# First spans' PSUM pieces evicted by ScalarE, small weights ahead of the angles, two normalised chunks in buffers of their own

### What is the reference?

```python
xn = _layernorm(x)                       # x: (16, 2048, 1024)
# attention, on xn as residual stream h:
h = xn
h = h + global_latent_attn(rmsnorm(h, norm1_w), g_wq, g_kv_down, g_k_up, g_v_up, g_wo)   # causal
h = h + local_gqa_attn(rmsnorm(h, norm2_w), l_wq, l_wk, l_wv, l_wo)                      # window 256
# each: q, k, v by projection (global: k, v from a latent of 256), 16 heads of 64, 4 key heads,
# rope and then an rms norm on q and k, softmax(q k / 8) v, times wo
s = h
g = silu(ffn(xn))                        # 1024 -> 4096 -> 1024, gelu, both weights fake-quantised to 8 bits, with LoRA
out = x + s * g
```

### Which lines change?

Which engine takes a piece out of PSUM is now told by `by_scalar`: besides latents and quantiser corrections, ScalarE takes the turned chunks 4 to 11 of the first sequence, the queries of spans 0 and 1, and keys, values and both turned forms of span 0; VectorE's sum of squares waits for them. All eight chunks of the query weights are cast by ScalarE (before: four, with four on VectorE). On VectorE the latent, key and value weights come ahead of the angles, with a semaphore of their own, so that the latents wait only for these and the queries for the eight. The sines stand behind the first query tile on ScalarE instead of right behind the weights. Normalised chunks 2 and 3 are written to buffers of their own instead of those of chunks 0 and 1.

```diff
--- before.py
+++ after.py
@@ -290,11 +290,11 @@
...
 W1_TICK = DONE[("xt", 0, 3)] + 1
+for _k in range(11):
+    at("ACT" if _k < 8 else "DVE", W1_TICK, "w1", _k)
 at("DVE", W1_TICK, "table", 0)
-for _k in range(11):
-    at("ACT" if _k < 4 else "DVE", W1_TICK, "w1", _k)
 for _k in range(2):
-    at("ACT", W1_TICK, "sines", _k)
+    at("ACT", DONE[("q", 0, 0, 1)] + 1, "sines", _k)
 at("POOL", T0[0], "wo1")
...
@@ -327,17 +327,30 @@
...
     at("SP", X_TICK[_u], "x_turn", _u)
+def by_scalar(pc):
+
+    kind, u = pc[:2]
+    if kind == "xt":
+        return u == 0 and 4 <= pc[2] < 12
+    return kind in ("lat", "cor") or (kind == "q" and u < 2) or (kind in ("kv", "qt", "kt") and u == 0)
+
+
 for pc in SLOT:
     _d = DONE[pc]
+    if by_scalar(pc):
+        at("ACT", _d + 1, *pc)
     if pc[0] in ("lat", "cor"):
-        at("ACT", _d + 1, *pc)
+        pass
     elif pc[0] in ("q", "qt", "kt", "lt", "sc1", "sc2"):
-        at("DVE", _d + 1, *pc)
+        if not by_scalar(pc):
+            at("DVE", _d + 1, *pc)
     elif pc[0] in ("xt", "st"):
-        at("DVE", _d + 1, *pc)
+        if not by_scalar(pc):
+            at("DVE", _d + 1, *pc)
         at("SP", _d + 2, "turn_store", *pc)
     elif pc[0] == "kv":
-        at("DVE", _d + 1, *pc)
+        if not by_scalar(pc):
+            at("DVE", _d + 1, *pc)
         at("DVE", _d + 1, "norm_a", *pc[1:])
...
@@ -446,6 +459,7 @@
...
     wo = take(8192, dims=(8, 1024))
+    x_off = top[0]
     vb = [take(4096, dims=(16, 2, 128))]
...
@@ -490,6 +504,9 @@
...
 
+    top[0] = x_off
+    xt_more = [take(1024) for _ in range(2)]
+
     top[0] = A0
...
@@ -529,7 +546,7 @@
...
 
-    w1_in, w1_set, wo1_in, wo2_in = sems("w1_in", 3), sem("w1_set"), sem("wo1_in"), sem("wo2_in")
+    w1_in, w1_set, kvw_set, wo1_in, wo2_in = sems("w1_in", 3), sem("w1_set"), sem("kvw_set"), sem("wo1_in"), sem("wo2_in")
     w2_in, w2_set, w2_st, wq2_in = sem("w2_in"), sem("w2_set"), sem("w2_st"), sem("wq2_in")
...
@@ -579,6 +596,10 @@
...
         return xb[m % 2], m % 2, (1 if m < 2 else m // 2)
+
+    def normed(m):
+
+        return xt_more[m - 2] if m in (2, 3) else xt[m % 2]
 
...
@@ -636,7 +657,7 @@
...
             if u == 0 and lc == 0:
-                t.wait_ge(w1_set, 11)
+                t.wait_ge(kvw_set, 3)
             free(pc)
...
@@ -649,6 +670,8 @@
...
                 input_in(u)
+                if u == 0:
+                    t.wait_ge(w1_set, 8)
                 if u == 8:
...
@@ -777,7 +800,7 @@
...
                 m = 16 * pc[1] + pc[2]
-                src = xt[m % 2]
+                src = normed(m)
                 t.wait_ge(xn_set, m + 1)
...
@@ -934,6 +957,50 @@
...
                 s_.activation(latf[:, lc, :], bank(fbank(pc)), AF.Copy).then_inc(fl_ev[b], 1)
+            elif kind in ("q", "kv"):
+                n, s, c, m = tile(arg[0], arg[1])
+                pc = (kind,) + arg
+                b = fsem(pc)
+                src = bank(fbank(pc))
+                rcol = r1b[:, m:m + 1]
+                s_.wait_ge(fl_ps[b], fcount(pc) + 1)
+                s_.wait_ge(r1_set, m + 1)
+                if kind == "q":
+                    if n >= 2:
+
+                        s_.wait_ge(nrm_set, n - 1)
+                    s_.activation(qk[n % 2][:, 512 * arg[2]:512 * (arg[2] + 1)], src, AF.Copy,
+                                  scale=rcol).then_inc(fl_ev[b], 1)
+                else:
+                    if arg[1] == 0:
+
+                        for j in range(2):
+                            s_.wait_ge(xn_st[j], 32)
+                    s_.activation(qk[n % 2][:, 1024:1280], src[:, 0:256], AF.Copy, scale=rcol)
+                    s_.activation(vb[0][:, c], src[:, 256:512].rearrange("p (a x) -> p a x", a=2), AF.Copy,
+                                  scale=rcol).then_inc(fl_ev[b], 1)
+            elif kind == "xt":
+                pc = (kind,) + arg
+                b = fsem(pc)
+                c0 = 1024 * fbank(pc)
+                j = turn_no(pc)
+                s_.wait_ge(fl_ps[b], fcount(pc) + 1)
+                if j >= 6:
+                    s_.wait_ge(tT_st[j % 2], 16 * (j // 2))
+                s_.activation(turned_in(pc), psbf[:, c0:c0 + 1024].rearrange("p (k q) -> p k q", k=8),
+                              AF.Copy).then_inc(fl_ev[b], 1)
+            elif kind in ("qt", "kt"):
+                u, t_ = arg
+                pc = (kind, u, t_)
+                b = fsem(pc)
+                c0 = 1024 * fbank(pc)
+                s_.wait_ge(fl_ps[b], fcount(pc) + 1)
+                if kind == "qt":
+                    s_.activation(q1f[0][:, :, 128 * t_:128 * (t_ + 1)],
+                                  ps16[:, c0:c0 + 1024].rearrange("p (a q) -> p a q", a=8), AF.Copy).then_inc(fl_ev[b], 1)
+                else:
+                    s_.activation(k1f[0][:, :, 128 * t_:128 * (t_ + 1)],
+                                  ps16[:, c0:c0 + 256].rearrange("p (a q) -> p a q", a=2), AF.Copy).then_inc(fl_ev[b], 1)
             elif kind == "norm_r":
...
@@ -958,7 +1025,8 @@
...
                     s_.wait_ge(n12_in, 32)
-                    s_.wait_ge(w1_in[0], 16)
+                if k % 4 == 0:
+                    s_.wait_ge(w1_in[k // 4], 16)
                 src6 = st_q[:, k, :].rearrange("p (a b c d e) -> p a b c d e", a=2, b=2, c=4, d=32, e=2)
...
@@ -1083,23 +1151,19 @@
...
         def w1(k):
-            if k < 8:
-                if k == 4:
-                    v.wait_ge(n12_in, 32)
-                    v.wait_ge(w1_in[1], 16)
-                permuted(wq[:, k, :], st_q[:, k, :], n12[:, k:k + 1]).then_inc(w1_set, 1)
-            elif k == 8:
+            if k == 8:
+                v.wait_ge(n12_in, 32)
                 v.wait_ge(w1_in[2], 48)
...
                     i = v.tensor_scalar(kvd[:, j, :], st_d[:, j, :], n12[:, j:j + 1], None, ALU.mult)
-                i.then_inc(w1_set, 1)
+                i.then_inc(kvw_set, 1)
             elif k == 9:
...
                                       halves(st_k[:, j, :]))
-                i.then_inc(w1_set, 1)
+                i.then_inc(kvw_set, 1)
             else:
-                v.tensor_copy(vup, st_v).then_inc(w1_set, 1)
+                v.tensor_copy(vup, st_v).then_inc(kvw_set, 1)
 
...
@@ -1161,6 +1225,8 @@
...
                 rcol = (r1b if a == 0 else r2b)[:, m:m + 1]
+                if kind == "kv" and arg[0] == 1:
+                    v.wait_ge(r1_set, m + 1)
                 if kind == "q":
...
@@ -1178,6 +1244,10 @@
...
                 v.wait_ge(fl_ev[fsem(kv)], fcount(kv) + 1)
+                for half in range(2):
+                    q = ("q",) + arg + (half,)
+                    if by_scalar(q):
+                        v.wait_ge(fl_ev[fsem(q)], fcount(q) + 1)
                 squares_free(ss_set, n + 1)
...
@@ -1267,11 +1337,11 @@
...
                 v.wait_ge(ln_rstd, m + 1)
-                if m >= 2:
+                if m >= 4:
                     v.wait_ge(xn_st[m % 2], 16 * (m // 2))
...
                     v.wait_ge(fl_ps[fsem(old)], fcount(old) + 1)
-                v.tensor_scalar(xt[m % 2], chunk(m)[0], st[:, 1:2], st[:, 4:5], ALU.add, ALU.mult).then_inc(xn_set, 1)
+                v.tensor_scalar(normed(m), chunk(m)[0], st[:, 1:2], st[:, 4:5], ALU.add, ALU.mult).then_inc(xn_set, 1)
                 v.tensor_scalar(st[:, 5:6], st[:, 2:3], st[:, 4:5], st[:, 4:5], ALU.mult, ALU.mult).then_inc(rms_ss, 1)
...
@@ -1461,7 +1531,7 @@
...
                 q.wait_ge(xn_set, m + 1)
-                q.dma_start(out=xnd[128 * m:128 * (m + 1), :], in_=xt[m % 2]).then_inc(xn_st[m % 2], 16)
+                q.dma_start(out=xnd[128 * m:128 * (m + 1), :], in_=normed(m)).then_inc(xn_st[m % 2], 16)
             elif kind == "turn_store":
...
@@ -1481,7 +1551,7 @@
...
                 if u == 1:
-                    q.wait_ge(w1_set, 11)
+                    q.wait_ge(w1_set, 8)
                 if u >= 2:
...
```

### What did one profiled run look like?

The page is one execution under the profiler, slowest core; times in us unless marked ns, Lnnn a source line. Parts: engine busy times, 40 slices in busy tenths (PEclk is TensorE's granted clock), DMA queues, the critical chain, the costliest instruction groups (busy, mean ns, idle before and its releaser), DMA issues.

```text
span 2802.8 us, 44667 instructions; the slowest of 8 cores (2785.3 to 2802.8 us)
## 1 busy us (share of the span) xinstructions
PE 2399.3 (86%) x14618; PEld 1028.0 (37%) x14768; DVE 1214.4 (43%) x1798; ACT 1337.6 (48%) x1883; POOL 623.3 (22%) x1001
## 2 busy tenths in 40 slices
PE   1568888887788888898888988779999999999997
PEld 1223333233232223344443433334444444444443
DVE  6676574666775644356555655310211201102102
ACT  2145677674456667755665555563123132132230
POOL 5021110001111100444665554650000000000000
PEclk9778999999799999888999988879999999999999
DMA  6121233433434441251332322547211211212111
GB/s 187 69 80 63 74 114 107 136 122 116 154 106 133 130 116 35 91 147 69 107 106 81 117 91 76 165 135 254 76 36 56 81 40 61 72 34 75 38 38 53
DMA packets 121135, 268.89 MB, mean 96 GB/s; under 512 B 21504, under 2 KB 26624, under 8 KB 120912
## 3 DMA queue, kind: packets, MB, share of 16 engines
q1 hardware_dynamic: 105472, 214.10, 23.3%
q0 software_dynamic: 14384, 47.72, 5.7%
q10 hardware_dynamic: 1056, 4.19, 0.4%
HBM read 191.52 MB, written 78.64 MB: 96 GB/s over the span
## 4 chain that ended last, share of the span: by engine, by line
PE 66%; DVE 11%; issue 11%; ACT 6%; DMA 4%; POOL 1%; DVEq 1%; SPq 0%; ACTq 0%; POOLq 0%
PE ps L880 16%; PE ps L893 16%; PE ps L836 6%; PE ps L656 6%; PE ps L711 6%; PE ps L819 6%; PE ps L846 5%; ACT arena L913 3%; DMA arena<-W_proj 2%; PE ps L680 1%; DVE arena L1182 1%; ACT arena L923 1%; PE ps L642 1%; DVE arena L1120 1%; PE ps L788 1%
## 5 line engine op out<-in xcount | busy, mean ns | idle before, releaser
L913 ACT ACTIVATE arena<-ps 128x1024 bf16<-128x1024 f32 (+2 forms) x768 | 736.7, 973 | 495.3 <-PE ps L819 492.4
L1364 POOL TENSOR_SCALAR_AFFINE_SELECT arena<-arena 128x256 bf16<-128x256 bf16 x512 | 243.8, 485 | 1188.6 <-ACT arena L913 1187.2
L880 PE MATMUL ps<-arena 128*128 128x512 bf16 x2048 | 443.3, 379 | 1.8 <-DVE arena L1244 1.8
L893 PE MATMUL ps<-arena 128*128 128x512 bf16 x2048 | 443.3, 379 | 0.0
L819 PE MATMUL ps<-arena 64*128 64x512 bf16 (+2 forms) x1984 | 305.6, 342 | 118.7 <-ACT arena L913 109.3
L1338 DVE SCALAR_TENSOR_TENSOR arena<-ps,arena 128x512 f32<-128x512 f32 x64 | 44.3, 692 | 718.6 <-PE ps L893 718.6
L836 PE MATMUL ps<-arena 128*64 128x512 bf16 (+2 forms) x1984 | 320.2, 358 | 22.9 <-DVE arena L1159 16.5
L711 PE MATMUL ps<-arena 128*128 128x512 bf16 x946 | 283.8, 414 | 40.3 <-DVE arena L1224 17.9
L846 PE MATMUL ps<-arena 128*64 128x512 bf16 (+3 forms) x1664 | 306.7, 377 | 0.0
L656 PE MATMUL ps<-arena 128*128 128x512 bf16 x952 | 271.9, 401 | 32.0 <-DVE arena L1244 14.8
L1041 ACT ACTIVATE arena<-ps,arena 128x512 bf16<-128x512 f32 x256 | 175.2, 687 | 250.9 <-PE ps L880 250.8
(11 more groups left out here) (119 smaller groups left out, 2388.5 us busy)
## 6 DMA issues: line engine op xcount, KB each, us to landing
arena<-W_fc SPq DMA_DIRECT2D x64, 512.0 KB, 3.9
arena<-W_proj SPq DMA_DIRECT2D x64, 512.0 KB, 5.0
arena<-x SPq DMA_DIRECT2D x32, 512.0 KB, 4.4
wqT<-arena SPq DMA_DIRECT2D x64, 256.0 KB, 2.2
arena<-x POOLq DMA_DIRECT2D x32, 512.0 KB, 4.5
out<-arena POOLq DMA_DIRECT2D x32, 512.0 KB, 5.3
arena<-xnT SPq DMA_DIRECT2D x15, 1024.0 KB, 5.6
xnd<-arena SPq DMA_DIRECT2D x32, 256.0 KB, 2.0
```

Source lines behind the costliest of these rows:

```text
L880: i = t.matmul(bank(fk % 4), wfcT[:, fk, k, :], fx[sp % 2][:, :, k, :], start=(k == 0), stop=(k == 7))
L893: i = t.matmul(bank(4 + n % 4), h2[:, fk, 128 * tci:128 * (tci + 1)], wpjT[:, 4 * half:4 * half + 4, fk // 8, fk % 8, :], start=(fk == 0), ...
L913: s_.activation(ptb[n % N_PT][:, :, q0:q1], ps[:, 1024 * j:1024 * (j + 1)].rearrange("p (h q) -> p h q", h=2)[:, :, q0:q1], AF.Exp, scale= ...
L1364: i = p.affine_select(out=ap, in_=ap, pattern=[[0, 2], [1, 128]], compare_op=ALU.is_ge, fill=0.0, base=0, channel_multiplier=-1)
```

### How fast was the old version?

| what | value |
|---|---|
| timed runs, us | 2807.1, 3043.67, 3077.52 (median 3043.67) |
| the profiled execution, us | 2804.35 |
| its span on the slowest core, us | 2802.8 (all cores 2785.3 to 2802.8) |
| TensorE matmul busy | 2399.3 us, 86% of the span |
| VectorE busy | 1214.4 us, 43% |
| ScalarE busy | 1337.6 us, 48% |
| GpSimd busy | 623.3 us, 22% |
| chain that ended last, by engine | PE 66%, DVE 11%, issue 11%, ACT 6%, DMA 4% |
| TensorE busy in 0:25, 25:50, 50:75, 75:100, 100:125 us | 2.68, 2.02, 10.68, 16.31, 8.79 us |
| VectorE busy in the same | 16.30, 15.16, 18.87, 22.64, 17.53 us |
| ScalarE busy in the same | 3.90, 11.08, 5.92, 2.55, 2.55 us |

### Faster or slower?

New time over old: 0.9968, so close to no change.

| | before | changed |
|---|---|---|
| timed runs, median, us | 2804.47 (8 runs) | 2794.96 (8 runs) |
| the same without disturbed executions, us | 2801.72 (5 runs) | 2794.06 (6 runs) |
| ratio to before, 95% interval | | 0.9968 (0.9957 to 0.9978) |
| span, median of the eight cores in the profiled execution, us | 2791.4 | 2783.2 |
| start of the first score exponential, median of the eight cores, us | 122.4 | 113.6 |

The change makes the kernel faster by 0.3%, 9.5 us between the medians; 24 us were forecast. Disturbed executions, with the cores of one die at a lower clock, are left out of every ratio, whose interval here stands for 6 to 12 us, and of the second row of medians, which are 7.7 us apart. The exponentials' starts are read from each core's ScalarE timeline.

A forecast was written before the change was run, and what follows sets the result against it. VectorE's order of work was taken to bound the kernel until the first score exponential; 12 + 9 = 21 us there and about 3 in the first span gave 24 us off 2804: 2780 us, range 2764 to 2797.

The forecast's parts named there:

- the right stretch: Opening up to the first score exponential at 121.69 us: said to be bound by the order of work on VectorE.
- the third of its three: Rotated tiles 13.7 us apart: evictions moved to idle ScalarE save up to 12 us, handoffs return about 3, leaving 9.
- 21 us were forecast: Gain by the first scores: 12 us at the first rotated tile plus 9 us over three tiles.
- 12 were forecast: First rotated tile: keeps about 12 of the 15 us gained at the first query's eviction, since the sines delay ScalarE.
- a bound from a busy share: From 75 to 100 us: VectorE busy 22.64 of 25 us, matmuls 16.31, ScalarE 2.55, so VectorE's order binds.
- ScalarE's eight chunks: Query weight casts in the opening: about twice the 6.77 us of four, overlapping the angles, ending near 43 us.
- the first query's eviction: First query leaving PSUM in the opening: near 48 us instead of 63.46.
- The wait for the store: Third chunk's normalisation on VectorE: would no longer wait 7.38 us for an earlier store.
- The first span: After the first scores: about 3 us more gained, as query and chunk pieces also leave VectorE there.
- The way to the other side: First span: in-order ScalarE stalls TensorE some 3 us at each of twelve pieces, 36 us lost, 2816 us; no separate chance.

### Why was the prediction right or wrong?

The prediction had the direction and named the right stretch, the opening before the first scores. It forecast 24 us and 2780; measured were 9.5 us and 2795. The term that failed is the third of its three: moving PSUM evictions from VectorE to ScalarE was to bring the tiles of the first span about 3 us closer together each, 9 us in all, and it brought nothing there. By the first score exponential 21 us were forecast and 8.8 measured: the first rotated tile (128 tokens' queries and keys after rope, four of which make span 0) came 11.8 us earlier, where 12 were forecast, but from the first to the last tile it took 37.8 us instead of 35.8 (medians of the eight cores).

**The main cause.** What the kernel gains comes in the main from the weights' new order and the two extra buffers, and not from the evictions. With the evictions put back on VectorE and the rest of the change kept, the kernel took the same: 0.9967 of the time before (interval 0.9950 to 0.9985) beside 0.9968 with them (0.9957 to 0.9978), with the first score exponential at 112.2 us beside 113.6, and 122.4 before. At the start of the second span it was 10.7 us ahead of the kernel before, with the evictions 12.3. With the evictions alone, the way from the first to the last rotated tile took 35.9 us, before 35.8. What the evictions are worth in the whole time is below what these runs resolve, some 6 us either way.

**Why the evictions brought nothing in the opening.** The prediction read a bound from a busy share: VectorE was busy 22.64 of 25 us, so work taken from it had to shorten the stretch. But a tile's way is a ring through three engines: TensorE's query needs a free bank, the bank needs the turned query of an earlier tile taken out, and on ScalarE that piece stood behind the row norm of a later chunk, which waits for VectorE's sums over that chunk, and these for its load. (A turned query is a rotated tile transposed by TensorE into a PSUM bank.) In the changed kernel the first one was ready at 74.68 us and taken out at 82.97; of these 8.3 us the last 4.3 went to that row norm, and TensorE stood 6.83 us for the bank. Placing the row norms of two chunks behind the turned pieces, and nothing else, made it 77.03 us, brought the last two tiles 10.0 and 7.6 us apart instead of 12.7 and 9.8, and the first exponential from 113.6 to 108.2 us (0.9932 of the time before, 0.9913 to 0.9952). The same order without the evictions was not run. The Trainium skill, PSUM — Partial Sum Buffer, section "Engine vs sequencer instructions", says that the queues of ScalarE, VectorE and GpSimd are strict FIFO; the trace agrees, with this ready piece held 4.3 us by a row norm of 0.29 us at the head of the list. The forecast size was too large as well: it counted 4 us of evictions from each of three gaps between tiles, but the trace of the kernel before has 4.1 us in each of the first two and 1.6 in the third.

**Why the tiles came no closer even without the evictions.** With the evictions put back it took 38.1 us from the first to the last tile, and with weights and sines alone 38.0, both over 2 us more than before. The first gap grew, from 13.6 to over 15 us, in every kernel with the new order of weights and sines, and in none without it. There VectorE waits for the load of the next input chunk: 0.6 to 2.6 us on all eight cores of the changed kernel, on none before. So the earlier first tile gave back some 2 us to a load that the prediction did not count. That this load is late because of the output weights' loads beside it is argued from the transfers below; no run moved those alone.

**The weights and the first rotated tile.** ScalarE's eight chunks were forecast at twice 6.77 us and took 13.45; the first query's eviction was forecast near 48 us and came at 48.74 (63.46 before). That the first rotated tile would keep 12 of these 15 us, the sines costing the rest, was right: by the medians of the cores it kept 11.8 of 16.2, and on the slowest core the sines with two table loads held ScalarE from 53.87 to 59.69 us, ahead of the first keys and values. That place cost time all the same: with the sines moved behind those keys and values, the first exponential came at 109.0 us (0.9938, 0.9915 to 0.9962). The Trainium skill, ScalarE: Activation LUTs, section "What ACT_TABLE_LOAD costs", gives 1283 ns for a load and about 1380 ns more for a drain; the load took 1.28 us here, but the next activation started 0.01 us behind it, so the drain does not show.

**The wait for the store.** That its 7.38 us would go was right as a mechanism, but not all of them counted: behind it stood the wait for the norm weights, which ended at 33.0 us in the changed kernel, where the casts began at 35.36 before. On the kernel before, the buffers alone moved the first exponential by 4.0 us and the order of weights and sines alone by 6.5.

**The first span.** 3 us were forecast for it; from the first exponential to the second span's first it took 80.8 us after and 84.3 before, 3.5 less (2.2 by the median of each core's own stretch). With the evictions put back it took 83.8, so here they do pay. The way to the other side, in which ScalarE's in-order waits in the first span cost 36 us, did not come about.

**What stays open.** At the second span's start the changed kernel was 12.3 us ahead in the median of the cores, at the end of the profiled executions 8.2. Cores of one execution differ by 21 us in their whole span, and no run isolated where those 4 us went.

### What carries over to other kernels?

A busy share of 90% on an engine does not by itself say that taking work from it shortens the stretch: follow one piece round all its engines and look for what stands at the head of each in-order list when the piece is ready. Before pieces are moved to an idle engine, look at that engine's idle time and what ended it; if it waits there for something slower, the moved pieces wait too, and their place in its list matters more than their cost. When a wait is removed, look at what the same list waits for next, and when work moves earlier, at the loads that it now meets.

### What did the runs show of the hardware?

Loads took longer beside loads that another engine had issued. The four loads of the output weights (`g_wo`, 512 KB each, issued by GpSimd) wait for the sines, so the change moved them later, onto the loads of the input chunks issued by SyncE. GpSimd's timeline, before and in the changed kernel:

```profile
52.25 6.17 POOL L1353 DMA_DIRECT2D arena<-g_wo  x4 [14.67 <-ACT arena L979]
...
59.00 2.62 POOL L1423 DMA_DIRECT2D arena<-g_wo  x4 [22.47 <-ACT arena L1047]
```

The list of transfers from 60 to 90 us has, for the kernel before (transfers, KB each, median us to landing),

```profile
arena<-x SPq DMA_DIRECT2D x2, 512.0 KB, 4.2
```

and for the changed kernel

```profile
arena<-g_wo POOLq DMA_DIRECT2D x3, 512.0 KB, 14.5
arena<-x SPq DMA_DIRECT2D x2, 512.0 KB, 10.9
```

The same two chunks took 10.9 instead of 4.2 us (9.3 to 12.1 against 4.2 to 5.6 over the eight cores), and VectorE waited for the first of them: 1.46 us in the changed kernel, 3.28 and 4.05 where the tiles came earlier. The Trainium skill, DMA: Bandwidth & Descriptors, section "Issuing engines are not separate DMA queues", says that DMAs started by different engines run on the same 16 engines and interleave; the trace agrees, with the 10.9 us. No run separates this from the chunks' own loads, which the change also put closer together: 4.8 us from one issue to the next, before 8.8.

The turned query is the same copy on both engines, but takes ScalarE longer: 1.01 us in the row of 82.97 us above, and on VectorE in the kernel before

```profile
88.50 0.68 DVE L1224 CAST arena<-ps 128x1024 bf16<-128x1024 f16 x1
```
